# The blocks between the experts and the local attention: six stages with orders of their own, with the layer norm behind them as one of the stages

## What was changed

Six stages instead of three: in step s a block s is combined, s-1 is scanned, s-2 has its output product, residual and second norm, s-3 and s-4 the MLP, and s-4 and s-5 the layer norm with its transposes. Each engine now has its own order of these parts within a step, and its own first step. The two bias additions move from DVE to POOL (`with_out_bias`, `with_last_bias`), ahead of the point where DVE needs them. The layer norm's application moves from DVE to ACT (`normed_block`, in place in `x_tm`, with the product of mean and rstd made on POOL), the copy to `x5` as well (`kept_block`); the transposes go through bank 5, which the second norm's transposes use too. The loads of the local attention's weights are issued once all blocks are combined, and the clearing of `qkT` and `vodd` goes to POOL's step 1. For this the memory of the later tiles is laid out anew (the order of the `sb(...)` lines, left out here), so that the loads don't touch what is still in use.

```diff
 EPS = 1e-5
...
         hm = sb("hm", [P, H1, 512], at=rt)
...
@@ -621,14 +625,17 @@
                     sp.dma_start(yg[:, n % 2, j, :, :], ybuf[r:r + 512, :].rearrange("(t p) c -> p t c", p=P))\
                       .then_inc(gathered[n % 2], 16)
+            sp.wait_ge(added, 2 * NS)
+            for dst, src in ((wl[:], d["wqkv"]), (rot[:], d["rot"]), (qks[:], d["qks"].partition_broadcast(P)),
+                             (wo[:], d["wo"]), (mask[0:WINDOW, :, :], d["mask"][0:WINDOW, :, 0:2 * WINDOW]),
+                             (mask[WINDOW:P, :, :], d["mask"][WINDOW:P, :, WINDOW:3 * WINDOW]),
+                             (ff1[:], d["ff1"]), (ff2[:], d["ff2"]), (ffb1[:], d["ffb1"]), (lgb[:], d["lgb"])):
+                sp.dma_start(dst, src).then_inc(late_loaded, 16)
+            sp.wait_ge(x3_ready, NS)
+            sp.dma_start(ffb2[:], d["ffb2"].partition_broadcast(P)).then_inc(late_loaded, 16)
             sp.wait_ge(z_added, NS + 1)
-            for dst, src in ((wl[:], d["wqkv"]), (wo[:], d["wo"]), (ff1[:], d["ff1"]), (ff2[:], d["ff2"]), (ffb1[:], d["ffb1"]),
-                             (ffb2[:], d["ffb2"].partition_broadcast(P)), (lgb[:], d["lgb"]),
-                             (mask[0:WINDOW, :, :], d["mask"][0:WINDOW, :, 0:2 * WINDOW]),
-                             (mask[WINDOW:P, :, :], d["mask"][WINDOW:P, :, WINDOW:3 * WINDOW]),
-                             (rot[:], d["rot"]), (qks[:], d["qks"].partition_broadcast(P))):
-                sp.dma_start(dst, src).then_inc(late_loaded, 16)
+            sp.wait_ge(late_filled, 1)
...
             half = P // 2
...
@@ -818,16 +825,44 @@
                 pool.wait_ge(y_ready, i + 1)
                 to = bass.IndirectOffsetOnAxis(ap=goes[:, i:i + 1], axis=0)
                 pool.indirect_dma_start(ybuf, to, yb[:, i, :], None).then_inc(y_stored, 16)
-            for s in range(NS + 1):
-                if s < NS:
-                    both_rstds(s)
-                if s >= 1:
-                    third_rstd(s - 1)
-            rstds(pool, ch, B, 0, var3_ready, rstd3_ready, mvl, rsl)
-            for t in (qkT, vodd):
-                ch.link(pool.memset(t[:], 0.0))
-            pool.nop().then_inc(late_filled, 1)
+            def fourth_rstd(n):
+                h = n % 2
+                pool.wait_ge(var3_ready, n + 1)
+                ch.settle()
+                ch.link(pool.tensor_scalar(rsl[:, h, :], mvl[:, h, :, 1], EPS, None, ALU.add))
+                ch.link(pool.tensor_tensor(rsl[:, h, :], rsl[:, h, :], neghalf[:, 0:4], ALU.pow))
+                ch.link(pool.tensor_tensor(nml[:, h, :], mvl[:, h, :, 0], rsl[:, h, :], ALU.mult))
+                pool.tensor_scalar(nml[:, h, :], nml[:, h, :], -1.0, None, ALU.mult).then_inc(rstd3_ready, 1)
+            def with_out_bias(n):
+                pool.wait_ge(x2_ready, n + 1)
+                pool.tensor_tensor(xo[:, n % 2, :, :], x2[:, n % 2, :, :], every4(ob_row[:]), ALU.add).then_inc(held, 1)
+            def with_last_bias(n):
+                pool.wait_ge(x2_ready, n + 1)
+                pool.tensor_tensor(x_tm[:, 4 * n:4 * n + 4, :], x2[:, n % 2, :, :], every4(w3b_row[:]), ALU.add)\
+                    .then_inc(held, 1)
+            def fill_late():
+                pool.wait_ge(y_stored, 16 * TILES)
+                for t in (qkT, vodd):
+                    ch.link(pool.memset(t[:], 0.0))
+                pool.nop().then_inc(late_filled, 1)
+            for s in range(NS + 5):
+                if 1 <= s <= NS:
+                    both_rstds(s - 1)
+                if s == 1:
+                    fill_late()
+                if s >= 5:
+                    fourth_rstd(s - 5)
+                if 2 <= s < NS + 2:
+                    with_last_bias(s - 2)
+                if 1 <= s <= NS:
+                    with_out_bias(s - 1)
+                if 2 <= s < NS + 2:
+                    third_rstd(s - 2)
             for l in range(L2):
                 def step(i, r, q, proj, scores, output, late):
...
@@ -1034,26 +1069,52 @@
                 wait(act, gate_done, n * H1 + t - 1)
                 act.activation(sg[:, t % 2, :], PS[:, t % 2, :], ACT.Silu, bias=gu_b[:, 1, t:t + 1])\
                    .then_inc(silu_done, 1)
-            for s in range(NS + 2):
-                one, two, three = s < NS, 1 <= s <= NS, s >= 2
-                if three:
-                    silu(s - 2, 0)
-                    silu(s - 2, 1)
-                    silu(s - 2, 2)
-                if one:
-                    norms(s)
-                if three:
-                    silu(s - 2, 3)
-                if one:
-                    scaled(s)
-                if two:
-                    second_norm(s - 1)
-                if one:
-                    scan_input(s)
-                if two:
-                    mlp_input(s - 1)
-            act.wait_ge(z_added, NS + 1)
+            def normed_block(n):
+                h = n % 2
+                act.wait_ge(rstd3_ready, n + 1)
+                settle(act)
+                for t in range(4):
+                    x = x_tm[:, 4 * n + t, :]
+                    ins = act.activation(x, x, ACT.Identity, bias=nml[:, h, t:t + 1], scale=rsl[:, h, t:t + 1])
+                ins.then_inc(xl_ready, 1)
+            def kept_block(n):
+                act.wait_ge(xl_ready, n + 1)
+                act.activation(x5[:, 4 * n:4 * n + 4, :], x_tm[:, 4 * n:4 * n + 4, :], ACT.Copy).then_inc(kept, 1)
+            def shifted_block(n):
+                b, h = n // 2, n % 2
+                act.wait_ge(xlT_done, n + 1 + 1)
+                act.activation(h_all[0:64, b, h * 512:h * 512 + 512], PS[0:64, 5, :], ACT.Copy)
+                act.activation(h_all[64:P, b, h * 512 + 1:h * 512 + 513], PS[64:P, 5, :], ACT.Copy).then_inc(h_ready, 1)
+            for s in range(1, NS + 5):
+                if 4 <= s < NS + 4:
+                    silu(s - 4, 3)
+                if 3 <= s < NS + 3:
+                    mlp_input(s - 3)
+                if s <= NS:
+                    norms(s - 1)
+                if 3 <= s < NS + 3:
+                    silu(s - 3, 0)
+                if s <= NS:
+                    scaled(s - 1)
+                if s >= 5:
+                    normed_block(s - 5)
+                if 3 <= s < NS + 3:
+                    silu(s - 3, 1)
+                if s >= 5:
+                    kept_block(s - 5)
+                if s <= NS:
+                    scan_input(s - 1)
+                if 2 <= s < NS + 2:
+                    second_norm(s - 2)
+                if 3 <= s < NS + 3:
+                    silu(s - 3, 2)
+                if s >= 5:
+                    shifted_block(s - 5)
             def to_shifted(b, h, base):
...
@@ -1388,6 +1446,8 @@
             def turn_second(n):
                 pe.wait_ge(xr3_ready, n + 1)
                 wait(pe, xn_ready, n)
+                if n >= 3:
+                    pe.wait_ge(h_ready, n - 3 + 1 + 1)
                 turn4(pe, 5, lambda t: xr3[:, t, :], xr3T_done)
             def gates_up(n, t):
@@ -1405,21 +1465,27 @@
                         mm = pe.matmul(PS[:, 4, t * P:(t + 1) * P], hm[:, k, t * P:(t + 1) * P], w3[:, k, :],
                                        start=(k == 0), stop=(k == H1 - 1))
                 mm.then_inc(mlp_done, 1)
-            for s in range(NS + 2):
-                if s >= 2:
-                    gates_up(s - 2, 0)
-                    gates_up(s - 2, 1)
-                if 1 <= s <= NS:
-                    ssm_out(s - 1)
-                if s >= 2:
-                    gates_up(s - 2, 2)
-                    gates_up(s - 2, 3)
-                if s >= 2:
-                    mlp_out(s - 2)
-                if s < NS:
-                    turn_norms(s)
-                if 1 <= s <= NS:
-                    turn_second(s - 1)
+            def turn_block(n):
+                pe.wait_ge(xl_ready, n + 1)
+                pe.wait_ge(xn_ready, min(n + 3, NS))
+                turn4(pe, 5, lambda t: x_tm[:, 4 * n + t, :], xlT_done)
+            for s in range(2, NS + 6):
+                if s < NS + 2:
+                    turn_norms(s - 2)
+                if 4 <= s < NS + 4:
+                    gates_up(s - 4, 2)
+                if s >= 6:
+                    turn_block(s - 6)
+                if 4 <= s < NS + 4:
+                    gates_up(s - 4, 3)
+                if s < NS + 2:
+                    ssm_out(s - 2)
+                if 3 <= s < NS + 3:
+                    turn_second(s - 3)
+                    gates_up(s - 3, 0)
+                    gates_up(s - 3, 1)
+                if 4 <= s < NS + 4:
+                    mlp_out(s - 4)
             def turned_inputs(src, ready, count, base):
...
@@ -1764,15 +1829,16 @@
             def residual(n):
                 h = n % 2
                 dve.wait_ge(ssm_done, n + 1)
-                ch.link(dve.tensor_tensor(x3[:, h, :, :], four(7), x2[:, h, :, :], ALU.add))
-                dve.nop().then_inc(x3_ready, 1)
```

(133 more changed lines are left out.)

## The computation

```python
def rmsnorm(x, w):
    rms = jnp.sqrt(jnp.mean(x * x, axis=-1, keepdims=True) + EPS)
    return x / rms * w

def diag_ssm(x, a, b, out_w, out_b):
    at = jnp.tanh(a)
    bx = x * b
    def step(prev, xt):
        nxt = at * prev + xt
        return (nxt, nxt)
    ...
    return jnp.einsum('btd,ed->bte', y, out_w) + out_b

def gated_mlp(x, w1_w, w1_b, w2_w, w2_b, w3_w, w3_b):
    g = jax.nn.silu(jnp.einsum('btd,hd->bth', x, w2_w) + w2_b)
    u = jnp.einsum('btd,hd->bth', x, w1_w) + w1_b
    return jnp.einsum('bth,dh->btd', g * u, w3_w) + w3_b

# _L1_attn_ref
x = x + diag_ssm(rmsnorm(x, n1_w), a, b, out_w, out_b)
x = x + gated_mlp(rmsnorm(x, n2_w), w1_w, w1_b, w2_w, w2_b, w3_w, w3_b)

# the whole network
x = _layernorm(x + _L0_attn_ref(x, ...))      # global attention
x = _layernorm(x + _L0_ffn_ref(x, ...))       # two of eight experts for each row
x = _layernorm(x + _L1_attn_ref(x, ...))      # the sublayer above
x = _layernorm(x + _L1_ffn_ref(x, ...))       # two layers of local attention and a gated MLP
```

## Baseline

| | before |
|---|---|
| device time, median of 3 runs | 2155.07 us (2152.52 to 2156.75) |
| the profiled execution's own time | 2155.71 us |
| its span in the trace | 2153.8 us |
| PE busy | 1789.0 us (83%) |
| DVE busy | 1536.0 us (71%) |
| ACT busy | 1276.9 us (59%) |
| POOL busy | 886.6 us (41%) |

### One profiled run, no edit

The page is one execution under the profiler, slowest core; times in us unless marked ns, Lnnn a source line. Parts: engine busy times, 40 slices in busy tenths (PEclk is TensorE's granted clock), DMA queues, the critical chain, the costliest instruction groups (busy, mean ns, idle before and its releaser), DMA issues.

```text
span 2153.8 us, 43142 instructions
## 1 busy us (share of the span) xinstructions
PE 1789.0 (83%) x13296; PEld 935.0 (43%) x13296; DVE 1536.0 (71%) x2914; ACT 1276.9 (59%) x3168; POOL 886.6 (41%) x863
## 2 busy tenths in 40 slices
PE   5899999999999986099947848998979689899793
PEld 2122222222222225088825525666656356666562
DVE  3888788887889934155556578888846388888566
ACT  2577787787788873055534327777743477777431
POOL 3422000000000006745533258898931289988312
PEclk8899999999999996599969959999989799999897
DMA  4344323222233122122120031111100011111000
GB/s 111 92 108 85 58 63 67 50 50 53 63 68 60 27 77 84 50 63 60 55 61 20 1 98 31 29 26 28 30 11 0 5 31 26 28 29 30 11 0 39
DMA packets 106423, 101.24 MB, mean 47 GB/s; under 512 B 19040, under 2 KB 79584, under 8 KB 105760
## 3 DMA queue, kind: packets, MB, share of 16 engines
q1 hardware_dynamic: 101920, 90.37, 18.4%
q0 software_dynamic: 4352, 8.95, 1.2%
HBM read 43.10 MB, written 39.26 MB: 38 GB/s over the span
## 4 chain that ended last, share of the span: by engine, by line
PE 50%; POOL 15%; DVE 13%; issue 10%; ACT 8%; DMA 2%; SPq 1%; DVEq 0%; POOLq 0%; ACTq 0%
PE PS L1218 10%; PE PS L1231 10%; PE PS L1192 6%; POOL rqk L839 4%; POOL qkr L845 4%; PE PS L1354 4%; DVE mx L1571 3%; PE PS L1533 3%; POOL xbuf L780 3%; PE PS L1362 3%; POOL qkr L851 2%; ACT pbuf L1082 2%; PE PS L1541 2%; PE PS L1468 2%; PE PS L1482 2%
## 5 line engine op out<-in xcount | busy, mean ns | idle before, releaser
L1571 DVE TENSOR_REDUCE mx<-PS 128x2 f32<-128x1024 f32 x512 | 603.2, 1221 | 115.8 <-PE PS L1192 113.7
L900 ACT ACTIVATE probs<-PS 128x512 f32<-128x512 f32 x1024 | 550.5, 597 | 171.1 <-PE PS L1218 166.2
L1218 PE MATMUL PS<-qst,kst 75*128 75x512 bf16 (+1 forms) x1024 | 317.6, 391 | 19.0 <-issue 11.7
L1231 PE MATMUL PS<-probs,vaug 128*32 128x512 f32 x2048 | 277.1, 613 | 0.1
L711 POOL CAST mparts<-mneg 128x16 bf16<-128x16 f32 x32 | 6.3, 196 | 648.8 <-DVE mneg L1575 648.8
L1082 ACT ACTIVATE pbuf<-PS,nb 128x128 f32<-128x128 f32 x512 | 183.6, 389 | 66.6 <-DVE nb L1882 66.6
L839 POOL TENSOR_TENSOR rqk<-rin,neghalf 128x16 f32<-128x16 f32 x64 | 209.0, 3266 | 5.3
L1445 PE MATMUL PS<-wl,hs 128*128 128x512 f32 x384 | 187.8, 626 | 8.4 <-DVE prod L1870 4.2
L1192 PE MATMUL PS<-kst,qst 64*128 64x512 bf16 x1024 | 167.9, 395 | 25.5 <-DMA kst<-parts_dram 10.3
L1218 PEld LDWEIGHTS PS<-qst,kst 75*128 75x128 bf16 (+1 forms) x1024 | 66.9, 99 | 267.1 <-ACT probs L900 225.4
L851 POOL TENSOR_TENSOR qkr<-qkr,rqk 128x512 f32<-128x512 f32 x128 | 156.6, 1244 | 11.4 <-POOL qkr L845 11.4
(11 more groups left out here) (245 smaller groups left out, 3279.0 us busy)
## 6 DMA issues: line engine op xcount, KB each, us to landing
xbuf<-zeros SPq DMA_DIRECT2D x32, 645.0 KB, 7.4
veven<-vodd SPq DMA_DIRECT2D x129, 128.0 KB, 2.3
qst<-parts_dram SPq DMA_DIRECT2D x288, 32.0 KB
kst<-parts_dram SPq DMA_DIRECT2D x288, 32.0 KB
xt<-xbuf SPq DMA_DIRECT2D x72, 64.5 KB, 1.9
parts_dram<-parts SPq DMA_DIRECT2D x6, 768.0 KB, 4.6
wpk<-in_moe_w SPq DMA_DIRECT2D x16, 256.0 KB, 4.7
yg<-ybuf SPq DMA_DIRECT2D x16, 256.0 KB, 3.2
```

The costliest lines, as they stand in the source:

```text
L900: act.activation(probs[:, s % 2, h, :], PS[:, score_bank(u, s, h), :], ACT.Exp).then_inc(exp_done, 1)
L1218: pe.matmul(PS[:, score_bank(u, s, h), :], kst[rows, u, h, kt * P:(kt + 1) * P], qst[rows, u, h, 512 * half:512 * half + 512], start=True, ...
L1231: mm = pe.matmul(PS[32 * h:32 * h + 32, VALUES, :], vaug[:, u, kt, h, :], probs[:, s % 2, h, :], start=(kt == 0), stop=(kt == TB - 1))
L1571: dve.tensor_reduce(mx[:, half, k % 2, h:h + 2, k % 8 // 2], PS[:, bank:bank + 2, :], AX.X, ALU.max, negate=True).then_inc(ring_used, 1)
```

## Expected

It took no engine as full in the old step, the one order making them wait; first gate product 1115, seven 15 us periods to 1220, last block 12, tail 11 give 1243 to 1244 against 1274.18: 2124 us, between 2113 and 2139.

## Measured

New time over old: 0.9833, so faster.

| | changed kernel |
|---|---|
| device time, median of 4 runs | 2120.57 us (2118.02 to 2123.34) |
| ratio to the kernel before, from runs side by side | 0.9833 (95% interval 0.9806 to 0.9859), about 36 us less |
| the profiled execution's own time, and its span | 2118.02 us, 2116.2 us |

The account below looks back on a forecast made before the run.

Parts of the forecast that it names:

- The 36 us go as a stretch; about 11 us of tail stay: Behind the blocks: 36.00 us of layer norm go as a stretch; the last block's addition to shifted copies take about 11.
- The weights start at about step 8 and land in time: Local attention's weight loads: 36 us at 139 GB/s, starting at about step 8 and landing in time.
- One set of transposes costs PE 1.1 us: Each step of the blocks: PE gains one set of transposes, 8.92 / 8 = 1.1 us, so about 14.3.
- PE stays the fullest engine, a period of 15 us: Steady steps of the blocks: PE stays the fullest engine at about 14.3 us, with an estimated period of 15 us.
- The sum: Whole stage: first gate product 1115, seven periods to 1220, last block 12, tail about 11; 30 us go before local attention.
- A warmer clock may give 1 or 2 us more behind the stage: Start of the local attention: a warmer clock may give 1 or 2 us more.
- The other side: handovers and POOL's added work stretch the steps to over 19 us: New steps: cross-engine waits stretch them; over 19 us the gain is gone, at 20 it is 2161 us; slower 0.04.
- The bias additions: Each step: DVE loses two additions of 0.7 us; POOL gains two at about 1.24 us.

## Afterwards

### Why the prediction was right

The main cause of the measured outcome: the layer norm no longer runs as a stretch of its own behind the blocks. It took 36.2 us there, and 9.7 us are left, 26.5 of the 34.9 us by which the stage from the first combine to the local attention became shorter. Of these 26.5, 3.2 come from moving POOL's clearing of two buffers away from the last block's normalization, which took 4.34 us beside it and 1.11 without. The shorter steps gave 12.1 us: by the chains of waits, POOL's work on the variances left the circle that set the step, which fell from 16.9 to 14.9 us. About 3 of the 12.1 are a granted clock that fell in the blocks before the change and not in the changed kernel's trace. A longer fill (first combine to first gate product) took 3.7 back; without POOL's bias additions it was 29.0 us in place of 30.3, and with the old orders and the clearing a step earlier 26.6, as before. Two runs separate the parts. With the norm put back into its loop and all else changed the kernel took 2140.84 us (0.9939 of before; the stage 177.7 us against 191.1 before and 156.2 changed). With the norm as a stage but the rest in the old orders it took 2137.76 us (0.9928; the stage 176.3 us). Either part alone gives 13 to 15 us of the stage, both together 34.9, more than the sum: in the old orders the norm lengthens the blocks from 128.3 to 140.0 us, in the new ones only from 114.6 to 116.2.

- **The 36 us go as a stretch; about 11 us of tail stay.** Right: 9.7 us. The norm's loop had DVE busy for 30.5 of 36 us and PE for 8.9, work that fits where both wait for each other. It was not the weight loads that made that stretch: with the loads done long before, the loop still took 32.9 us, and of the 3.3 that it lost the clearing accounts for 3.2.
- **The weights start at about step 8 and land in time.** Right, and it mattered: with the loads issued after the last sum the tail was 19.4 us in place of 9.7 and the kernel took 2129.8 us (0.988 of before). The size was off: the 5 MB took 18.6 us from first issue to landing in that run, where 36 us were taken from the mean rate over the whole norm stretch. That mean held idle time of the queues.
- **One set of transposes costs PE 1.1 us.** Mis-sized. That price came from the norm's loop, where the granted clock was 0.56, much of it at 1.2 GHz. In the steps the clock is 1.00 (2.4 GHz), a set is busy for 0.60 us in place of 1.11, and PE goes on to the next product 0.44 to 0.75 us after it began. Part of that falls into a gap that PE had anyway, so all eight cost 1.6 us, with the norm's other work, and PE was busy for 13.38 us of a step and not for 14.3. The Trainium skill ("TensorE: Matmul & The Clock Gate", Part 1) has the engine start at half its clock after idling; the granted clocks of 0.51 in the fill and 1.00 in the steps agree.
- **PE stays the fullest engine, a period of 15 us.** The number was right (14.9 us), the reason not, and so the number owes something to luck. DVE was busier (13.54 us of 14.89 against PE's 13.38): the terms of the forecast give it 11.9 and leave out the 2.0 us for which POOL's additions hold up its combine. And the step is not set by what either of them has to do: with the norm's work taken out of the steps, and with POOL's additions back on DVE, it stayed at 14.9 us. What sets it in those two kernels, by the chain of waits, is a circle of handovers PE, DVE, PE, ACT, PE. In the changed kernel DVE's own path is as long, within 0.2 us. No run changed that circle by itself, so this is read from the trace and not shown by an experiment.
- **The sum.** From first combine to first gate product 31.9 us were forecast and 30.3 measured; seven periods 105 and 98.8 (the first took only 11.1 us, since no older block's MLP stands in it, and the last two, without a combine, 14.5 and 13.6); the last block 12 and 17.4, since in the new orders its last two gate pairs wait a step behind the previous block's output product; the tail 11 and 9.7. The misses partly cancel: 160 us against 156.2. Another 3.5 us of the profiled executions' difference lie ahead of the stage, where the change touches nothing; that point lay anywhere from 1077 to 1087 us in the traces of five kernels that agree up to there, so these 3.5 us are chance.
- **A warmer clock may give 1 or 2 us more behind the stage.** It didn't last. The granted clock of the first 26 us of the local attention was 0.83 against 0.76, and the first scores came 15.8 us after the first product in place of 17.1; but from the first product to the end both kernels took the same, 880.4 and 879.6 us.
- **The other side: handovers and POOL's added work stretch the steps to over 19 us.** It didn't come: the six stages' step was 14.9 us. With the norm taken into the old three stages (and the additions on VectorE) a step did grow, from 16.9 to 18.3 us, because the norm's statistics then stood on the circle that sets it; so a stage taken in can stretch the steps, but that run had neither the six stages nor POOL's additions that the forecast feared. The 2161 us given for a period of 20 us are a slip, too: seven periods at 5 us more than 15 make 2159.
- **The bias additions** were forecast to spare DVE 1.4 us a step. They gave nothing that can be told: 2118.3 us with them back on DVE (0.9842) against 2120.57 (0.9833). POOL's additions hold up DVE's combine by 2.0 us, more than they take off it, and a wait for PE takes up either, in the changed kernel only just.

### What to carry to other kernels

A loop over all blocks in which one engine works and the others wait is best priced as a stretch: what goes is its length less one block's latency, here 36.2 less 9.7 us, and what comes back is the growth of the steps that take it in, here 1.6 us with an order for each engine and 11.7 us with one common order (a lower granted clock included). Loads that such a loop hid must be moved ahead with it, and what ran beside the loop and held it up, here a clearing of buffers, is no part of the gain from taking the loop apart. Prices of TensorE work taken from a stretch at a low granted clock are too high for one at full clock, and an engine's busy time in a step doesn't say that it sets the step: look for the wait that stays when its work is taken away.

### What the runs showed of the hardware

- Two additions on POOL (1.33 and 1.31 us, 128x512, operands in SBUF) made four DVE instructions with two SBUF operands take 3.17 us in place of 1.14; the last of them ran 1.36 us, where one takes about 0.3, and ended just behind POOL's second addition. The Trainium skill ("SBUF — State Buffer", the section on the two separate sides of SBUF) says that the port pair shared by VectorE and GpSimd goes to one instruction at a time, also where VectorE has two SBUF inputs and GpSimd reads SBUF. The trace agrees for these additions. It shows no such hold for POOL's power on 4 numbers per partition: DVE's first combine takes its usual 1.13 us beside one of 1.04 us:

```profile
1150.49 1.04 POOL L835 TENSOR_TENSOR rsl<-rsl,neghalf 128x4 f32<-128x4 f32 x1
1150.54 1.13 DVE L1813 SCALAR_TENSOR_TENSOR yin<-yg,wpair,xs 128x128 f32<-128x128 f32 x4
```

- POOL's clearing of 128x3328 and 128x2048 numbers (2.97 and 1.83 us) beside four DVE normalizations of 128x128 in SBUF made them take 4.34 us in place of 1.11; they ended 0.15 us behind the second clearing.
- With loads running at 210 GB/s beside a full step its length changed by 0.02 us (14.89 and 14.91).
